# Cross attentions of a two-layer decoder: one transfer for each half's row maxima, lower query blocks built by halves, block copies spread over the sample

### What is the reference?

```python
q, k, v = split(x @ Wq + bq), split(ctx @ Wk + bk), split(ctx @ Wv + bv)
scores = einsum('bhqd,bhkd->bhqk', q, k) / sqrt(16)        # x0: masked
out = einsum('bhqk,bhkd->bhqd', softmax(scores), v)        # x1: then out @ Wo + bo
x = layernorm(x + out)
```

### Which lines change?

The lower queries go by one sample at a time into `q2`, and the maxima of a half go by one transfer into rows of `q2` too. POOL builds `q2b` in two halves, each after its maxima have landed; the scores wait for POOL and no longer for the transfer. The four ACT copies into `q1b` are placed after exponentials 2, 3 and 4 of the stage. In x0 the sum with the residual moves from DVE to POOL. In both, variance and normalization move to an earlier place in the stage, in x1 together with the output projection (bank 7 instead of 3), by half a stage or more. At the entry the values of the third sample are computed ahead of its keys.

```diff
-                    def max_rows(s, gp):                       # SP
-                        sp.wait_ge(sem("x_q2b"), s + 1)
-                        for j in range(4):
-                            sp.dma_start(xa["q2b"][s % 2][1:2, j, 2 * gp:2 * gp + 2].bitcast(F32), xa["mr"][j:j + 1].bitcast(F32)).then_inc(sem(f"x_m{gp}"), 16)
+                    def lower_queries(s):
+                        b = s % 2
+                        sp.wait_ge(sem("x_qL"), s // 2 + 1)
...
+                        for e in range(2):
+                            sp.dma_start(xa["q2"][0::2, e::2, b].bitcast(F32), xa["qs"][64 * e:64 * e + 64, :, S * b:S * b + S]).then_inc(sem(f"x_q2_{b}"), 16)
+                    def max_rows(s, gp):
...
+                        sp.dma_start(xa["q2"][1::32, 2 * gp:2 * gp + 2, s % 2].bitcast(F32), xa["mr"][:].bitcast(F32)).then_inc(sem(f"x_m{gp}"), 16)
...
                     for s in range(s0, s0 + B):
+                        max_rows(s, 1)
...
-                        max_rows(s, 1)
-                        if t and t + 2 < B:
+                        if t + 2 < B:
                             keys(s + 2)
+                            lower_queries(s + 2)
                         if t + 3 < B:
                             contexts(s + 3)
                         if t + 1 < B:
                             max_rows(s + 1, 0)
...
-                    def block_queries(s):                      # POOL
-                        g.wait_ge(sem("x_q2"), 32 * (s // 2 + 1))
-                        nc.gpsimd.tensor_tensor(xa["q2b"][s % 2][:], ...)
+                    def block_queries(s, gp):
+                        g.wait_ge(sem(f"x_q2_{s % 2}"), 32 * (s // 2 + 1))
+                        g.wait_ge(sem(f"x_m{gp}"), 16 * (s + 1))
...
+                        gr = slice(2 * gp, 2 * gp + 2)
+                        nc.gpsimd.tensor_tensor(xa["q2b"][s % 2][:, :, gr], xa["q2"][:, gr, s % 2].bitcast(F32).unsqueeze(1).broadcast_to([P, 4, 2, S]),
+                                                quarter[:].unsqueeze(2).unsqueeze(3).broadcast_to([P, 4, 2, S]), ALU.mult).then_inc(sem("x_q2b"), 1)
+                    def add_outputs(s):
+                        g.wait_ge(sem("x_o"), s + 1)
+                        g.wait_ge(sem("x_xb"), s + 1)
+                        nc.gpsimd.tensor_tensor(res[:, s % 2], res[:, s % 2], xtok[:, s], ALU.add).then_inc(sem("x0_res"), 1)
...
+                        block_queries(s, 1)
...
+                        if l == "x0" and t:
+                            add_outputs(s - 1)
+                        if l == "x0" and even is not None:
+                            deviation(l, even)
+                        if l == "x1" and odd is not None:
+                            deviation(l, odd)
+                        if t + 1 < B:
+                            block_queries(s + 1, 0)
...
                         exponentials(s, 2)                     # ACT
                         if t and t + 2 < B:
                             upper_keys(s + 2, 1, 7)
+                        if t + 2 < B:
+                            block_queries(s + 2, 0)
                         exponentials(s, 3)
                         if t + 1 < B:
                             max_rows(s + 1, 0)
+                        if t + 2 < B:
+                            block_queries(s + 2, 1)
                         exponentials(s, 4)
...
+                        if t + 2 < B:
+                            block_queries(s + 2, 2, 3)
                         exponentials(s, 5)
...
                         if t in (1, 3):
-                            queries((t + 3) // 2, 3 if l == "x0" else 2)
-                        if t + 2 < B:
-                            block_queries(s + 2)
+                            queries((t + 3) // 2, 3)
...
+                        maxima(s + 1, range(8, 12))            # DVE
                         if l == "x0" and even is not None:
-                            residual(even)
-                        maxima(s + 1, range(7, 12))
+                            moments(even)
+                        if l == "x1" and odd is not None:
+                            moments(odd)
...
                         if n % 3 == 0 and k == 0:              # PE
-                            pe.wait_ge(sem(f"x_m{gp}"), 64 * (s + 1))
+                            pe.wait_ge(sem("x_q2b"), 2 * s + gp + 1)
```

More of the change, by code:

```diff
@@ L271, in keys, with queries @@
                                 sp.dma_start(xa[to][s % 3][i::2, e::2].bitcast(F32), xa["ks"][n][64 * e:64 * e + 64].bitcast(F32)).then_inc(sem("x_" + to), 16)
[L273 to L282, removed]
-                            for e in range(2):
-                                sp.dma_start(xa[to][i::2, e::2].rearrange("p m b q -> p m (b q)").bitcast(F32),
-                                             xa["qst"][half][64 * e:64 * e + 64].bitcast(F32)).then_inc(sem("x_" + to), 16)
+                    def queries(j):
+                        sp.wait_ge(sem("x_qH"), PAIRS * int(x[1]) + j + 1)
+                        if j:
+                            sp.wait_ge(sem("x_q1b"), 4 * (s0 + 2 * j))
+                        for i in range(2):
+                            for e in range(2):
+                                sp.dma_start(xa["q1"][i::2, e::2].rearrange("p m b q -> p m (b q)").bitcast(F32),
+                                             xa["qH"][64 * e:64 * e + 64].bitcast(F32)).then_inc(sem("x_q1"), 16)
@@ new lines, in lower_queries @@
+                    def lower_queries(s):
+                        b = s % 2
+                        sp.wait_ge(sem("x_qL"), s // 2 + 1)
+                        if s >= s0 + 2:
+                            sp.wait_ge(sem("x_q2b"), 2 * s - 2)
+                        else:
+                            sp.wait_ge(sem("x_q2set"), int(x[1]) + 1)
+                        for e in range(2):
+                            sp.dma_start(xa["q2"][0::2, e::2, b].bitcast(F32), xa["qs"][64 * e:64 * e + 64, :, S * b:S * b + S]).then_inc(sem(f"x_q2_{b}"), 16)
@@ L287, in max_rows @@
                     def max_rows(s, gp):
                         sp.wait_ge(sem("x_mr"), 2 * s + gp + 1)
-                        sp.wait_ge(sem("x_q2b"), s + 1)
-                        for j in range(4):
-                            sp.dma_start(xa["q2b"][s % 2][1:2, j, 2 * gp:2 * gp + 2].bitcast(F32), xa["mr"][j:j + 1].bitcast(F32)).then_inc(sem(f"x_m{gp}"), 16)
+                        if s >= s0 + 2:
+                            sp.wait_ge(sem("x_q2b"), 2 * s + gp - 3)
+                        else:
+                            sp.wait_ge(sem("x_q2set"), int(x[1]) + 1)
@@ L305, in _ @@
                     contexts(s0 + 2)
-                    queries(0, "q1", "q2")
+                    queries(0)
+                    lower_queries(s0)
                     keys(s0 + 1)
+                    lower_queries(s0 + 1)
                     if l == "x0":
@@ L310, in _ @@
                     max_rows(s0, 0)
+                    queries(1)
                     if l == "x0" and LAYERS > 3:
                         load_weights("a1", [0])
-                    queries(1, "q1")
-                    keys(s0 + 2)
                     for s in range(s0, s0 + B):
                         t = s - s0
+                        max_rows(s, 1)
                         if t in (2, 4):
-                            queries(t // 2 + 1, "q1")
-                        if t in (0, 2, 4):
-                            queries(t // 2 + 1, "q2")
-                        max_rows(s, 1)
-                        if t and t + 2 < B:
+                            queries(t // 2 + 1)
+                        if t + 2 < B:
                             keys(s + 2)
+                            lower_queries(s + 2)
                         if t + 3 < B:
@@ L463, in lower_queries @@
                         nc.gpsimd.tensor_tensor(flat(xa["qs"][:]), flat(xa["qs"][:]), flat(xa["qH"][:]).bitcast(F32), ALU.subtract).then_inc(sem("x_qL"), 1)
-                    def block_queries(s):
-                        g.wait_ge(sem("x_q2"), 32 * (s // 2 + 1))
+                    def block_queries(s, gp):
+                        g.wait_ge(sem(f"x_q2_{s % 2}"), 32 * (s // 2 + 1))
+                        g.wait_ge(sem(f"x_m{gp}"), 16 * (s + 1))
                         if s >= s0 + 2:
                             g.wait_ge(sem("x_sp"), 6 * (s - 1))
-                        nc.gpsimd.tensor_tensor(xa["q2b"][s % 2][:], xa["q2"][:, :, s % 2].bitcast(F32).unsqueeze(1).broadcast_to([P, 4, G4, S]),
-                                                quarter[:].unsqueeze(2).unsqueeze(3).broadcast_to([P, 4, G4, S]), ALU.mult).then_inc(sem("x_q2b"), 1)
+                        gr = slice(2 * gp, 2 * gp + 2)
+                        nc.gpsimd.tensor_tensor(xa["q2b"][s % 2][:, :, gr], xa["q2"][:, gr, s % 2].bitcast(F32).unsqueeze(1).broadcast_to([P, 4, 2, S]),
```

(127 more changed lines are left out.)

### Where does the old version spend its time?

The page is one execution under the profiler, slowest core; times in us unless marked ns, Lnnn a source line. Parts: engine busy times, 40 slices in busy tenths (PEclk is TensorE's granted clock), DMA queues, the critical chain, the costliest instruction groups (busy, mean ns, idle before and its releaser), DMA issues.

```text
span 1065.3 us, 16721 instructions
## 1 busy us (share of the span) xinstructions
PE 853.6 (80%) x6304; PEld 760.8 (71%) x6304; DVE 587.6 (55%) x1134; ACT 378.8 (36%) x669; POOL 378.7 (36%) x229
## 2 busy tenths in 40 slices
PE   3998667777886959999677989886777778778994
PEld 3888556666665959999666778676566666668994
DVE  3766543434441353787676865655544456337886
ACT  3433434443433623345012131223355444312331
POOL 2522503242522222432046496953113232023441
PEclk9977879888986869999888999997799889859998
DMA  6101332323201211120010000014323221010110
GB/s 201 47 0 48 86 107 65 86 83 87 63 15 63 79 40 40 40 79 2 0 35 1 1 1 0 21 36 121 81 58 81 69 70 44 1 59 30 45 44 31
DMA packets 33398, 54.89 MB, mean 52 GB/s; under 512 B 6972, under 2 KB 26204, under 8 KB 32208
## 3 DMA queue, kind: packets, MB, share of 16 engines
q1 hardware_dynamic: 32790, 51.31, 16.6%
q10 hardware_dynamic: 542, 2.68, 0.8%
HBM read 30.34 MB, written 0.82 MB: 29 GB/s over the span
## 4 chain that ended last, share of the span: by engine, by line
PE 59%; DVE 17%; issue 10%; ACT 5%; SPq 4%; POOL 3%; DMA 2%; DVEq 0%; POOLq 0%; ACTq 0%
PE PB L1448 33%; PE PB L1614 5%; PE PB L1657 4%; PE PB L1893 3%; PE PB L1641 3%; PE PB L1642 3%; PE PB L1874 2%; DVE xn L967 2%; PE PB L1639 2%; SPq L291 1%; SPq L271 1%; DVE kg L1328 1%; SPq L284 1%; ACT ksH L654 1%; POOL vp L550 1%
## 5 line engine op out<-in xcount | busy, mean ns | idle before, releaser
L1614 PE MATMUL PB<-k,q1b 128*100 128x362 f32 x256 | 99.8, 400 | 74.4 <-issue 29.4
L763 ACT ACTIVATE xp<-PB 128x800 f32<-128x800 f32 (+1 forms) x96 | 80.5, 839 | 160.9 <-PE PB L1642 160.6
L1614 PEld LDWEIGHTS PB<-k,q1b 128*100 128x100 f32 x256 | 46.8, 184 | 101.0 <-issue 43.8
L1156 DVE TENSOR_REDUCE xmx<-PB 100x1 fp32r<-100x361 f32 x128 | 65.6, 530 | 63.3 <-PE PB L1614 61.7
L1641 PE MATMUL PB<-q1b,k 128*128 128x400 f32 (+1 forms) x192 | 75.7, 394 | 9.8 <-DMA q2b<-xmr 8.1
L1260 DVE TENSOR_TENSOR hL<-h,hH 128x400 fp32r<-128x400 f32 x64 | 62.9, 995 | 23.8 <-ACT hH L853 23.8
L1642 PE MATMUL PB<-q2b,k 128*128 128x400 f32 (+1 forms) x192 | 74.0, 386 | 0.0
L424 POOL TENSOR_TENSOR cL<-craw,cH 128x768 fp32r<-128x768 f32 x16 | 29.1, 1819 | 124.2 <-ACT cH L645 124.2
L550 POOL TENSOR_TENSOR vp<-a1v,rows 100x4096 f32<-100x4096 f32 x8 | 68.5, 8558 | 1.9 <-ACT a1v L882 1.9
L1153 DVE CUSTOM_DVE_ANT_0 slotH<-PB,pen 100x361 fp32r<-100x361 f32 x64 | 34.1, 533 | 58.7 <-PE PB L1614 58.6
L1448 PE MATMUL PB<-xH,slotH 128*128 128x256 f32 (+3 forms) x136 | 43.1, 317 | 25.0 <-DVE xL L1043 13.8
(11 more groups left out here) (290 smaller groups left out, 2567.1 us busy)
## 6 DMA issues: line engine op xcount, KB each, us to landing
k<-ksH SPq DMA_DIRECT2D x64, 181.0 KB, 3.1
f0raw<-we_dram SPq DMA_DIRECT2D x8, 1024.0 KB, 4.6
craw<-ctxT_dram SPq DMA_DIRECT2D x16, 384.0 KB, 4.1
k<-ksL SPq DMA_DIRECT2D x32, 181.0 KB, 3.1
f1raw<-wf_dram SPq DMA_DIRECT2D x12, 384.0 KB, 3.1
q<-qstH SPq DMA_DIRECT2D x32, 100.0 KB, 2.3
wraw<-wx_dram SPq DMA_DIRECT2D x5, 512.0 KB, 3.5
q2b<-xmr SPq DMA_DIRECT2D x128, 0.8 KB
```

What stands on the lines that cost most here:

```text
L763: nc.scalar.activation(xa["p"][0:CHUNK[c], c, 2 * gp:2 * gp + 2].rearrange("p g j q -> p g (j q)"), PB[0:CHUNK[c], bank:bank + 2, 0:2 * ST ...
L1156: ins = nc.vector.tensor_reduce(at, sc, AX.X, ALU.max)
L1614: nc.tensor.matmul(PB[0:S, h % 2, 0:NK], xa["q1b"][s % 3][:, h % 4, h // 4], xa["k2"][s % 3][:, h // 4], start=True, stop=True).then_inc(s ...
```

### What were the times without the change?

| what | value |
|---|---|
| time, median of 3 runs | 1063.4 us (1058.76 to 1063.61) |
| profiled execution, its own time / span | 1067.1 us / 1065.3 us |
| busy in the span | PE 853.6 us (80%), DVE 587.6 (55%), ACT 378.8 (36%), POOL 378.7 (36%) |
| granted TensorE clock, mean | 0.887 |
| chain that ended last | PE 59%, DVE 17%, issue 10%, ACT 5%, POOL 3%, DMA 2% |
| POOL L470, all of a sample's `q2b`, x16 | 2855 ns each |
| ACT L763, exponentials, x96 | 839 ns each |
| stage of one sample, 192.00 to 220.00 | PE busy 21.87 us, DVE 12.79, ACT 12.00, POOL 8.85; clock 0.88 |
| last transfer of maxima of x0, start and time in the chain | 316.26, 1.74 us |

### Faster or slower?

The edit saved 5.2% of the run time.

The changed kernel takes 1010.0 us (median of 4 runs, 999.27 to 1012.22), the kernel before 1063.51 us beside it. The ratio is 0.9482 with a 95% interval of 0.9418 to 0.9545: 53.5 us faster, outside the forecast range (1014 to 1048) by 4 us. The profiled execution of after was the fastest of its runs, 999.27 us at a mean granted clock of 0.923, where the others lay at 0.907 to 0.920; the profiled execution of before took 1067.1 us, longer than any of the timed runs beside it (1058.76 to 1064.1). So the profiles differ by 68.2 us, more than the medians.

What follows compares the result with a forecast made beforehand. PE was taken to set the pace inside the cross attentions, with gaps. Gains of 25 + 5 + 3 + 2 less 4 made 31 us, so 1032 us, 8 in 10 between 1014 and 1048.

Steps and rivals of the forecast that it cites:

- the gap: PE's stops before the first maxima's matmul at ten sample changes, 29.4 us, read as waiting for ACT's copies; 25 us gained.
- the clock: Slower PE matmuls for a few us behind each gap, 0.54 instead of 0.34 us; about 0.5 us per sample change, 5 us back.
- 2 us, at the exits: At the exits of the cross attentions, the earlier normalization was to save some 2 us.
- The maxima's transfers: Waits for maxima at entry and exit: four issues become one, POOL's half now follows the landing; nearly 1 us each, 3 us.
- The return: New PE wait for POOL's half at 14 sample changes, 0 to 1 us lost in each, 4 us in all.
- The strongest way to the other side: In-order POOL's next half stands behind the deviation awaiting DVE's variance; if 3 to 4 us late in most stages, 1068 us.

### Why was the prediction wrong?

Its reading of the gap was right. It said that the 29.4 us named "issue", in which PE stands before the first maxima's matmul of a sample, are ACT's four copies at the end of the stage. With the copies moved alone, these waits were gone and the kernel took 1024.35 instead of 1063.41 us; with the copies alone put back into the changed kernel, 30.7 us of them came back. Moving them was forecast to give 25 us of waiting plus 5 of clock; alone they gave 39. In the profiles of that kernel and of the one before, PE's idle time in the two cross attentions fell by 22.5 us, near the 25, and its busy time for the same instructions by 13.7 us, not by 5.

**The step that failed first is the clock.** The forecast put about 0.5 us a change of samples, 5 us in all, on the slow stretch behind each gap. Measured with the whole change, PE's busy time for the same instructions in the two cross attentions fell from 331.1 to 302.5 us, 28.6 us, as the granted clock rose from 0.87 and 0.84 to 0.94 and 0.93. The two levels are 1.2 and 2.4 GHz (0.50 and 1.00 of full speed): a 400-column matmul took 0.54 us behind the gap and 0.34 elsewhere. The trace before had the size of it. Right behind one gap and behind the next (stretch, length, busy us of PE, PEld, DVE, ACT, POOL, granted clock, DMA share, GB/s), and the matmuls with the values behind the first:

```profile
185.00:189.20 4.20, 4.20 (x57) 3.35 (x57) 1.08 (x4) 1.60 (x2) 3.36 (x2) 0.64 0.49 98
212.30:216.30 4.00, 3.99 (x56) 3.35 (x56) 1.08 (x4) 1.62 (x2) 3.06 (x3) 0.65 0.02 4
...
187.02 2.23 PE L1657 MATMUL PB<-xp,xv 128*32 128x100 f32 x48
```

The clock there was 0.64 and 0.65; 4.2 us at 0.64 are 1.5 us more than the same work at full speed, an estimate from this row, three times what the forecast took for one gap. The 48 matmuls took 2.23 us and elsewhere 1.24. That the gaps themselves cost the clock is shown by filling them: with 132 useless matmuls at the stages' start in the kernel before, and no wait taken away, the kernel's own matmuls in the cross attentions took 303.3 instead of 331.1 us and the kernel 1050.25 instead of 1063.41 us. The Trainium skill, "TensorE: Matmul & The Clock Gate", Part 1, says that the throttled state is the default and that activity releases it; this run agrees, for more activity alone raised the clock. Part of the 28.6 us is the choice of executions: the one profiled of the changed kernel was its fastest, the one of before slower than the timed runs beside it. Taking the 34.0 us by which PE's idle time fell as fixed, 53.5 less 34.0 leaves 19.5 us for the clock at the medians: an estimate from these rows, and still nearly four times the forecast.

**The waits for DVE were not in the sum at all.** The sum gave the residual and variance moves 2 us, at the exits, which no run takes by themselves. In the changed kernel PE's waits for DVE's maxima before L1614 fell from 29.6 to 10.6 us. With the copies left at the end of the stage, those moves and the order at the entry were worth 19.4 us together (1048.1 to 1028.66 us). But with the copies moved they were worth 3 us (1013.01 to 1010.0 us), and the intervals of the two ratios overlap. So this omission accounts for little of the miss in the whole change.

**The maxima's transfers were sized at 3 us.** Their part alone gave 13 us (1061.35 to 1048.1 us), and on top of the moved copies 11 us (1024.35 to 1013.01 us). In the two profiles of this last step PE's idle time fell by only 3.9 us (88.4 to 84.5) and its busy time by 13.3 (317.4 to 304.1), so that here too much was clock, though part of that is the choice of executions again; which of the waits held the clock down was not tested. The waits for the maxima before the change stood at the entry, of 5.0 and 5.2 us, where SP had keys and queries to issue ahead: the maxima of x0 were ready at 138.80 and their transfer began at 143.05. Counting what one transfer saves missed that the change also moves the third sample's keys behind it.

**The return was put at 4 us and was 27.6.** The prediction named it rightly, a new wait for POOL at 14 changes of samples, but took the time at which the maxima are issued from the trace before and added only two lower-query transfers, 1.3 us. In that trace the maxima of this change of samples were ready at 174.27 (173.96 plus 0.31, below) and issued at 176.50, 2.2 us later:

```profile
173.96 0.31 ACT L756 ACTIVATE xmr<-PB 4x200 fp32r<-4x200 f32 x1
```

In the changed kernel it was 5.7 us (ready at 181.50, issued at 187.18), behind nine other transfers. With the maxima issued first, these waits went from 27.6 to 2.3 us.

These misses partly offset each other in waiting: forecast 26 us net (25, 3 and 2 less 4), measured 34.0. That the two are as near as that is in part luck. Of the 22.5 us by which the change gave more than the 31 forecast, 8 are thus waiting and, by the estimate above, 14.5 clock. The strongest way to the other side, POOL late behind the variance, did not come: POOL stood idle for 5.31 us before the half at 189.95 us, so that the waits for it had another cause, and at 27.6 us they were less than what was taken away.

The main cause of the outcome is thus idle gaps of PE at the change of samples and in the stage, 34.0 us of them taken away in the two cross attentions, and the lower clock that they brought with them, 28.6 us in the profiles and about 19.5 us at the medians. The largest part is the copies, 39.1 us alone; the copies and the maxima's path give 48.3 us (1061.35 to 1013.01). But no part carries it alone: everything but the copies gives 34.7 us, and all together 53.5, not the sum.

### What carries over to other kernels?

Where PE has repeated gaps of a few microseconds, price each at its length plus the slow stretch behind it, read from the granted clock of that stretch over all the stages, not from one matmul. Where two parts of a change take away waits at the same place, their gains don't add: 39 and 35 us gave 53. And a transfer that others wait for is late by all that stands ahead of it in the queue that issues it, so compare the time at which its data are ready with the time at which it is issued.

### What did the runs show of the hardware that was not expected?

- Adding work made the kernel faster: 132 matmuls with a result nobody reads, 26.65 us of PE busy, took 13 us off (ratio 0.9885, 0.9839 to 0.9931), and cut the busy time of the kernel's own matmuls by 27.8 us.
- The granted clock differs between executions of one kernel, and the time with it: the changed kernel took 999.27 us at 0.923 and 1012.22 us at 0.907. The stretch before the cross attentions, whose program is the same, was 111.2 us at 0.86 in the profile of the kernel before and 107.1 us at 0.90 in that of the changed one. That the clock comes out differently from run to run is stated in the Trainium skill too, "TensorE: Matmul & The Clock Gate", Part 1, of the slow matmuls at a kernel's start.
- POOL's operation on half of the elements took 1521 ns, on all 2855 ns: 53% for half.
